# A two-layer graph network on one core: the exchange between row ranges respread, its inverses joined, the last hops unsplit, and half of an evacuation given to VectorE

**Profiler page.** One profiled execution on the slowest core, in us unless ns is written; L12 is line 12 of the kernel. 1 busy time (PEld: TensorE's weight loads), 2 busy tenths in 40 slices (PEclk: granted clock), 3 DMA queues, 4 the chain that ended last, 5 costly groups with the idle time before them and its releaser, 6 DMA issues. The chain is left out here.

```text
span 2840.9 us, 26367 instructions
## 1 busy us (share of the span) xinstructions
PE 2583.4 (91%) x8326; PEld 1562.2 (55%) x8326; DVE 1728.2 (61%) x1873; ACT 1464.2 (52%) x1668; POOL 2094.6 (74%) x1817
## 2 busy tenths in 40 slices
PE   6877779889999999999999999989999999888874
PEld 3544446555556565656665666655666556554543
DVE  4555657646766775676656666565566544546774
ACT  4544556546655655565546544564454645433333
POOL 5555668658887987798868877787787877657665
PEclk9988989989999999999999999999999999999997
DMA  8667989878899898989789998996888967668981
GB/s 233 195 165 211 256 188 229 204 178 200 234 226 221 210 260 197 218 210 251 198 214 211 236 228 203 226 213 182 224 209 227 205 165 175 137 144 239 290 227 40
DMA packets 494688, 588.29 MB, mean 207 GB/s; under 512 B 18387, under 2 KB 453334, under 8 KB 494550
## 3 DMA queue, kind: packets, MB, share of 16 engines
q10 hardware_dynamic: 237248, 310.68, 43.0%
q1 hardware_dynamic: 257302, 275.95, 39.7%
HBM read 548.54 MB, written 38.01 MB: 206 GB/s over the span
## 5 line engine op out<-in xcount | busy, mean ns | idle before, releaser
L955 DVE TENSOR_TENSOR sq<-lg,sq 128x1024 f32<-128x1024 f32 x512 | 624.0, 1219 | 837.6 <-ACT lg L629 837.2
L800 PE MATMUL lg<-q_sb,k_sb 128*128 128x512 f32 x3072 | 1005.5, 463 | 69.2 <-DVE sq L955 66.1
L948 DVE STREAM_TRANSPOSE adjT<-nat 128x1024 f32<-128x1024 f32 x800 | 959.6, 1224 | 103.7 <-DMA nat<-in_adj 103.4
L815 PE MATMUL acc<-sq,m_sb 128*128 128x512 f32 x2048 | 981.8, 602 | 0.0
L629 ACT ACTIVATE lg<-lg,gb_col 128x1024 f32<-128x1024 f32 x512 | 556.2, 1086 | 810.7 <-PE lg L800 787.8
L456 POOL TENSOR_TENSOR adj_lo<-adjT,adj_hi 128x1024 fp32r<-128x1024 f32 x256 | 606.3, 2376 | 311.3 <-ACT adj_hi L636 311.0
L800 PEld LDWEIGHTS lg<-q_sb,k_sb 128*128 128x128 f32 x3072 | 585.6, 191 | 417.4 <-issue 223.8
L450 POOL TENSOR_TENSOR degp<-degp,adjT 128x512 f32<-128x512 f32 x496 | 637.0, 1284 | 94.9 <-DVE adjT L948 53.8
L452 POOL TENSOR_TENSOR degp<-degp,adjT 128x512 f32<-128x512 f32 x496 | 636.1, 1282 | 38.9
L815 PEld LDWEIGHTS acc<-sq,m_sb 128*128 128x128 f32 x2048 | 393.4, 193 | 353.0 <-issue 319.6
L625 ACT ACTIVATE sq<-adjT 128x1024 f32<-128x1024 f32 x512 | 538.4, 1052 | 88.7 <-DVE adjT L948 75.8
(11 more groups left out here) (95 smaller groups left out, 717.2 us busy)
## 6 DMA issues: line engine op xcount, KB each, us to landing
nat<-in_adj SPq DMA_DIRECT2D x408, 512.0 KB, 7.1
nat<-in_adj ACTq DMA_DIRECT2D x392, 512.0 KB, 9.4
k_sb<-k_split ACTq DMA_DIRECT2D x56, 1024.0 KB, 9.2
m_sb<-messages ACTq DMA_DIRECT2D x56, 512.0 KB, 11.0
y_s<-y_split SPq DMA_DIRECT2D x21, 512.0 KB, 14.7
k_split<-k_sb SPq DMA_DIRECT2D x8, 1024.0 KB, 8.8
q_split<-nat SPq DMA_DIRECT2D x14, 512.0 KB, 10.3
q_sb<-q_split ACTq DMA_DIRECT2D x14, 512.0 KB, 14.6
```

Source lines behind the costliest of these rows:

```text
L800: last = nc.tensor.matmul(lg[g % 2][:, bank(slot)], k_sb[j % 2][:, kp, tile_at(2 * t.v + slot)], q_sb[:, qp, bank(h)], start=(kp == 0 and ...
L815: last = nc.tensor.matmul(acc[:, bank(h)], m_sb[j % 2][:, tile_at(2 * t.v + slot)], sq[g % SQR][:, bank(slot)], start=(at in (0, V) and sl ...
L948: nc.vector.transpose(adjT[t.n % RING][:, :].rearrange("p (k c s) -> p k c s", k=2, s=BLK), nat[ch.buf][:, :, 2 * t.v * BLK:(2 * t.v + 2) ...
L955: nc.vector.tensor_tensor(sq[g % SQR][:, :], lg[g % 2][:, :], sq[g % SQR][:, :], ALU.mult).then_inc(gated, 1)
```

**Old kernel.**

| what | value |
|---|---|
| median of three runs | 2842.59 µs (2838.69 to 2843.53) |
| profiled execution, its own time | 2842.74 µs |
| its span in the trace | 2840.9 µs, so 1.8 µs lie around the span |
| busiest engines over the span | PE 91%, POOL 74%, DVE 61%, ACT 52% |
| moved by DMA | 588.29 MB, mean 207 GB/s |

**Reference program.**

```python
def _L0(x, adj):                       # gated layer
    messages = x @ W_msg + b_msg
    logits = (messages @ W_q) @ (messages @ W_k).T / sqrt(128) + gate_bias
    gates = sigmoid(logits) * adj * adj
    updated = relu(concat([x, gates @ messages], 1) @ W_upd + b_upd)
    return (updated - mean) * rsqrt(var + eps) * ln_gamma + ln_beta

def _L1(x, adj, W, b):                 # adjacency normalised by degrees
    a = adj + eye;  d = rsqrt(sum(a, -1))
    return relu((a * d[:, None] * d[None, :]) @ x @ W + b)

x = layernorm(x + _L0(x, adj))
x = layernorm(x + _L1(x, adj))
```

**Patch.**

- **Exchange respread.** `MID` gives its pieces more steps: the second norm's inverse moves from step 12 to 18, its normalisation from 14 to 21, the last addition from 21 to 29. `cols` (the transposed `x` and the residual rows) moves from step 0 to 20 steps before the range, and waits for its own column's store alone, not for all. `beta` moves 16 steps before the range. `HOP_START` goes from 24 to 30.
- **`hop_ps` let go earlier.** ACT copies the transposed rows from PSUM into `rows_sb` (`rows_out`, new), and statistics and normalisation work there; hops wait for that copy. The transpose and addition of `y` are done in two halves through one bank.
- **Joint inverses.** The inversion of the degrees goes into the first norm's: one chain of small operations over 16 columns in place of two over 8.
- **Four buffers from the start.** The prologue's scratch moves to `sT`, so all four `nat` buffers serve range 0; their first loads are issued at the program's start, half of them by ACT ahead of all its work. `x` of a column is loaded six steps ahead of its use.
- **Unsplit last hops.** The 64 hops of the last column are never split, and read `y` directly from `agg_col` (`y_rows`). `KEPT_BACK` goes from 12 to 8 blocks, so that 16 hop-only tiles move from the tail into range 7; the last exchange has a table of its own (`LAST`), and some pieces of `FIN` come a step earlier.
- **Evacuation.** The second half of the aggregate is copied out of PSUM by DVE (`evacuate_second`, new), not by ACT.

```diff
-HOP_START = 24
-KEPT_BACK = 12
+HOP_START = 30
+KEPT_BACK = 8
-EARLY = 2 * NC
+MID = dict(cols=-20, beta=-16, evac0=-3, deg=0, evac1=1, deg_rd=1, upd=3, relu=4, rows=5, rows_rd=6, stat1=7, inv1=8,
+           norm1a=12, norm1b=13, gamma=14, affine=16, stat2=18, inv2=18, norm2a=21, norm2b=22, ya=23, yb=24, x1=24,
+           yhi=25, ylo=25, keep=27, yt0=26, yadd0=27, yt1=28, yadd1=29)
+LAST = dict(MID, relu=3, rows=4, rows_rd=4, stat1=5, inv1=5, norm1a=7, norm1b=7, gamma=8, affine=9, stat2=10, inv2=10,
+            norm2a=12, norm2b=12, ya=13, yb=13, x1=13, yt0=15, yadd0=15, yt1=15, yadd1=16)
-FIN = dict(res=-4, z=1, scale=2, bias=3, stat=4, inv=4, norm=5, out=6)
+FIN = dict(res=-4, z=1, scale=2, bias=2, stat=3, inv=3, norm=5, out=5)
...
-        buf = n % 2 if n < EARLY else n % NAT
+        buf = n % NAT
...
-        if t.v in SPLIT_V:
+        if t.v in SPLIT_V and t.col < NC - 1:
...
-        in_h = [part(nat[2 + n // 4], n % 4) for n in range(8)]
+        in_h = [sT[:, n * CW:(n + 1) * CW] for n in range(8)]
...
             def load_cols(c):
-                if c == 0:
-                    sp.wait_ge(xT_kept[0], DMA * NC // 2)
-                    sp.wait_ge(xT_kept[1], DMA * NC // 2)
+                sp.wait_ge(xT_kept[c % 2], DMA * (c // 2 + 1))
...
-            load_chunk(sp, 0, (0, 2, 1, 3))
+            load_chunk(sp, 0, (0, 1))
             load_x(1)
-            load_chunk(sp, 1, (0, 2, 1, 3))
+            for n in range(1, NAT):
+                load_chunk(sp, n, (0, 1))
...
-                    if c + 1 < NC:
-                        load_x(c + 1)
+                if step % (2 * V) == 2 and 2 <= (c := step // (2 * V) + 2) < NC:
+                    load_x(c)
...
+            def newton(w):
+                y, work, x_ = rs[:, 0:w], sd[:, 0:w], root[:, 0:w]
+                link(nc.gpsimd.tensor_scalar(y.bitcast(I32), x_.bitcast(I32), -0.5, float(0x5F3759DF),
+                                             ALU.mult, ALU.add))
+                for n in range(3):
+                    link(nc.gpsimd.tensor_tensor(work, y, y, ALU.mult))
+                    link(nc.gpsimd.tensor_tensor(work, work, x_, ALU.mult))
+                    link(nc.gpsimd.tensor_scalar(work, work, -0.5, 1.5, ALU.mult, ALU.add))
+                    link(nc.gpsimd.tensor_tensor(y, y, work, ALU.mult))
...
             def invert1(c):
                 pool.wait_ge(var1, c + 1)
+                pool.wait_ge(deg_rd, c + 1)
                 pool.wait_ge(x1_rd, 2 * c)
-                inverse().then_inc(inv1, 1)
+                inverse(2 * KT, dinv[:, c * KT:(c + 1) * KT]).then_inc(inv1, 1)
...
+            def rows_out(c):
+                act.wait_ge(rows_ps, c + 1)
+                nc.scalar.activation(rows_sb[:, :], mid_ps(c)[:, :], ACT.Copy).then_inc(rows_rd, 1)
...
+            for n in range(NAT):
+                load_chunk(act, n, (2, 3))
             act.wait_ge(const_in, 12 * DMA)
...
-                    done = (step - MID["rows"] - 1) // RANGE
-                    if done > 0 and done < NC:
-                        pe.wait_ge(n_rd, 2 * done)
-                    done = (step - MID["yt"]) // RANGE
-                    if done > 0 and done < NC:
-                        pe.wait_ge(yt_added, done)
+                    done = min((step - MID["rows"] - 1) // RANGE, NC - 1)
+                    if done > 0:
+                        pe.wait_ge(rows_rd, done)
+                    done = min((step - MID["yt0"]) // RANGE, NC - 1)
+                    if done > 0 and visit.bank == 1:
+                        pe.wait_ge(yt_added, 2 * done)
...
+            def evacuate_second(c):
+                dve.wait_ge(agg_done, (c + 1) * RANGE)
+                dve.wait_ge(yt_ps, 2 * c)
+                dve.wait_ge(ylo_rd, c)
+                nc.vector.tensor_copy(half_of(agg_col[:, :], 1), permuted(acc[:, bank(1)], 2)).then_inc(acc1_out, 1)
```

More of the change, by code:

```diff
@@ L293, in at_mid @@
         def at_mid(name, step):
+            if step == NC * RANGE + LAST[name]:
+                return NC - 1
             c, off = divmod(step - MID[name], RANGE)
-            return c - 1 if off == 0 and 1 <= c <= NC else None
+            return c - 1 if off == 0 and 1 <= c < NC else None
         def at_fin(name, step):
@@ L312, in mid_ps, with yt @@
             return lg[0] if c == NC - 1 else hop_ps
+        def yt(c, part):
+            return lg[1][:, bank(part)] if c == NC - 1 else hop_ps[:, bank(1)]
         fused_loads = [(rg, c) for rg in range(NC) for c in range(rg - 1)]
@@ L545, in _ @@
                     add_beta(c)
-                if (c := at_mid("dinv", step)) is not None:
-                    invert_degrees(c)
                 if (c := at_mid("inv1", step)) is not None:
@@ L555, in _ @@
                     invert2(c)
-                if (c := at_mid("ylo", step)) is not None:
+                if (c := at_mid("ylo", step)) is not None and c < NC - 1:
                     y_low(c)
@@ L745, in _ @@
                         scale_y(c, part)
-                if (c := at_mid("yhi", step)) is not None:
+                if (c := at_mid("yhi", step)) is not None and c < NC - 1:
                     y_high(c)
@@ L875, in rows, with y_columns @@
                 transposes(mid_ps(c), rows_sb[:, :]).then_inc(rows_ps, 1)
[L877 to L879 removed]
+            def y_columns(c, part):
+                pe.wait_ge(y_rd, 2 * c + part + 1)
+                pe.wait_ge(rows_rd, c + 1)
                 if c < NC - 1:
[L881 to L882 removed]
+                    pe.wait_ge(added, visits_before((c + 1) * RANGE))
+                    pe.wait_ge(yt_added, 2 * c + part)
+                for k, src in enumerate(HALVES[part]):
+                    last = nc.tensor.transpose(yt(c, part)[:, tile_at(k)], y_rows[:, tile_at(src)], ident[:, :])
+                last.then_inc(yt_ps, 1)
             def z_rows(c):
                 pe.wait_ge(added, len(visits) - 2 * NC + 2 * c + 2)
[L886 removed]
+                pe.wait_ge(yt_added, 2 * NC)
                 pe.wait_ge(z_rd, max(0, c - 1))
@@ L915, in _ @@
                     rows(c)
-                if (c := at_mid("yt", step)) is not None:
-                    y_columns(c)
+                for part in range(2):
+                    if (c := at_mid("yt" + "01"[part], step)) is not None:
+                        y_columns(c, part)
                 if (c := at_pro("xt", step)) is not None:
@@ L1062, in _ @@
                     k_low(c)
+                if (c := at_mid("evac1", step)) is not None:
+                    evacuate_second(c)
                 if (c := at_mid("deg_rd", step)) is not None:
@@ L1068, in _ @@
                     stat2(c)
-                if (c := at_mid("yadd", step)) is not None:
-                    add_y(c)
+                for part in range(2):
+                    if (c := at_mid("yadd" + "01"[part], step)) is not None:
+                        add_y(c, part)
                 if (c := at_fin("stat", step)) is not None:
```

109 lines of the change are left out of this document (43 added, 66 removed).

**Estimate beforehand.** PE, busy 91% of the span, was taken as the bound, leaving its waits and the tail to win; -42 - 32 - 26 - 15 - 14 - 65 = -194 against 2840.9, plus 1.8 around it, gave 2650 µs, range 2590 to 2720.

**After the run.** The kernel now needs 6.3% less time.

The changed kernel takes 2662.86 µs (median of four runs, 2662.14 to 2663.39), the kernel before 2842.7 in the same comparison: a ratio of 0.937, 95% interval 0.9354 to 0.9386. The forecast was 2650, its range 2590 to 2720. The profiled execution spans 2661.5 µs.

A forecast was written before the change was run, and what follows sets the result against it.

The forecast's parts named there:

- Range 0, -42: Range 0: x loaded earlier, less clock loss, against a later start and late transfers; 42 µs shorter in all.
- That wait goes: Range 0: PE's 46.1 µs idle before the transposes of x disappears, since x is issued six steps ahead.
- the start's 8.4: Start of range 0: ACT's eight chunk transfers delay its first work, and all of the range, by 8.4 µs.
- Range 1, -32: Range 1: transposed x hidden (22), exchange pause gone (7), one chunk wait shortened (3.1); 32 µs shorter.
- the pause: Exchange steps: ACT stands 8.17 µs for POOL's inverse, delaying DVE and PE; its removal gives 7 in range 1.
- one step more, 3.1: Range 1: with HOP_START 30 the first spread-out hop-only chunk frees its buffer sooner, shortening a chunk wait by 3.1 µs.
- Ranges 2 to 5, -26: Ranges 2 to 5: the respread exchange recovers 6.5 of each range's 8.3 µs excess, 26 µs in all.
- more than the 8.17: Exchanges, ranges 2 to 5: normalisation seven steps (21.8 µs) later exceeds ACT's 8.17 µs wait for POOL's inverse.
- the pause only moves: Rival: POOL or ACT is late at another step, 7 µs in each of seven exchanges; 2699 µs, chance 0.09.
- Range 6, -15: Range 6: the exchange pause and the hops' wait for the addition of y through hop_ps shrink; 15 µs shorter.
- Tail, -65: Tail: 24.6 µs from eight fewer opening steps, 40 from the unsplit last column; together 65 µs shorter.
- a steady rate of 17.5 a column: Tail's last column: transfers at 300 GB/s become the next bound, 17.5 µs for each output column.

The follow-up runs named there:

- a change of one number: Changed kernel with POOL coming to an exchange's first inverse at step 10 instead of 8: 2639.48 µs, ratio 0.9282.
- the experiment with one chunk first: Changed kernel with ACT issuing only its half of the first chunk at the start, the other three just before the first keys' high part: 2665.16 µs, ratio 0.9373.

**Why the prediction was right, and where it was wrong.**

- *Range 0, -42 and -47.8.* Size right, reason half right. "That wait goes" is true and was worth 18.3 alone; the prediction gave the early load of `x` all 46.1 and did not see that DVE's waits with two chunk buffers come next. In the changed kernel the 46.1 are gone, PE's work is 13.4 shorter at a granted clock of 0.99 (11 at 0.95 forecast), PE's first work comes 7.6 later, and its waits for DVE's copy are 4.8 longer: 47.1 together. That the start's 8.4 came out in size (the first gate product ends 7.7 later) is luck, for ACT was not what held it: its eight issues were over at 0.72 + 13.82 = 14.54, and PE came late, its first work waiting for the last constant until 15.82. ACT's timeline, then PE's:

```profile
0.72 13.82 ACTq L288 DMA_DIRECT2D nat<-in_adj  x8
18.18 1.28 ACT L693 ACT_TABLE_LOAD   x1 [18.18 <-PE lg L901]
```

```profile
15.82 1.64 PE L899 MATMUL lg<-agg_col 1*128 1x384 f32 x2 [15.82 <-DMA agg_col<-in_L_gnn_b]
```

  Small transfers that SP issued landed behind ACT's chunk parts: with those parts held back until the constants are there, PE's first work comes at 8.17. The rule of the Trainium skill that the prediction weighed ("Trainium Kernel Development and Optimization", Key Constraints) says that transfers from both issuers run on the same DMA engines and interleave. The trace agrees, by the 15.82 and the 8.17. The 21.6 that was estimated from that rule for the end of ACT's hold missed: the hold ended at 14.54.
- *Range 1, -32 and -44.8.* The wait for the transposed `x` and the pause went as forecast (the excess of steps 0 to 29 fell by 29.4, for 29). The term that was mis-sized is "one step more, 3.1": the excess of steps 30 to 63 fell by 15.4. DVE's two chunk waits there, 15.66 and 18.23 before, are now:

```profile
445.07 2.37 DVE L953 STREAM_TRANSPOSE adjT<-nat 128x1024 f32<-128x1024 f32 x2 [6.72 <-DMA nat<-in_adj]
520.41 1.25 DVE L953 STREAM_TRANSPOSE adjT<-nat 128x1024 f32<-128x1024 f32 x1 [14.69 <-DMA nat<-in_adj]
```

  The same 30 for 24 gave 14 in the kernel before, where the landing times above make it a matter of what else is loaded at that moment. That a wait at the range's end stays was right.
- *Ranges 2 to 5, -26 and -9.6.* The step that failed is "more than the 8.17": moving the normalisation later does not help when POOL idles ahead of the first inverse and is late at all that follows. ACT waiting for POOL at a later step, which the prediction named as a sign of being wrong, is what the trace shows. This is the rival "the pause only moves", at 24 µs over ranges 2 to 6 and not 49, and a change of one number took it back.
- *Range 6, -15 and 0.* The exchange gave its part (excess of steps 0 to 29 down by 11.6). The prediction set no price on 48 hop-only tiles in 34 steps instead of 40; it costs 11.4, which appears when it is added to the kernel before and goes when the two steps with a border between chunks are taken out of the changed one.
- *Range 7, -14 and -18.3.* Right: no chunk wait, no wait of the first hop, and 329.3 µs where PE works 327.0.
- *Tail, -65 and -58.7.* Right in its parts: unsplit hops gave 38 in the kernel before (40 forecast), four chunks fewer in it about 27 (24.6). These make 65; with the same tiles, all unsplit in the last column, the tail of the experiment with twelve chunks kept back is 6.5 longer than that of the kernel before with unsplit hops alone (271.8 and 265.3). No run separates that, and the changed kernel's own tail differs by up to 9 from experiment to experiment (236.7 to 245.9). The transfers are the next bound as said, but not as a steady rate of 17.5 a column: the first columns take PE's 15.5 and later ones up to 23.7, and that the mean is 17.4 is in part luck.
- *The copy on VectorE, nothing.* Right, as far as the runs can tell.

**What to carry to other kernels.**

A wait that is moved must be followed on the engine that caused it: if that engine idles ahead of its own late input and has little slack a step, it stays late until the first consumer that cannot wait, and coming to the input later can be worth more than coming early. A load's price is not its own wait but that of the next resource behind it (here, by what is left over, chunk buffers), and work spread more densely should be checked for steps in which one group ends and the next begins.

**What the runs showed of the hardware.**

- An issuer with many transfers still to land was held. Issuing two parts of 512 KB took SP 0.86 µs, 0.43 each. Six in a row behind them took 20.53, the first of it with ACT's eight beside them, and six took ACT 12.34 in the experiment with one chunk first. SP in the changed kernel:

```profile
7.23 0.86 SPq L288 DMA_DIRECT2D nat<-in_adj  x2
...
10.50 20.53 SPq L288 DMA_DIRECT2D nat<-in_adj  x6
```

  The Trainium skill ("DMA: Bandwidth & Descriptors", Issuing engines are not separate DMA queues) says that issuing from several engines saves only issue time, usually small against the transfer; for the first two parts that holds. For the six behind them the time on the issuer, 20.53, was longer than the 15.7 from issue to landing that is the median of SP's parts there, and the measurement decides.
- In the chain of small dependent POOL operations of an inverse the number of operations counted, and hardly their width: 17, most of them on 16 columns, took 5.0 µs (820.81 to 825.81), and 16 on 8 columns 4.5 (857.93 to 862.47), 0.29 and 0.28 each. By this estimate, joining two inverses of 8 columns saves nearly the whole of one.
